# Relative-position attention on one core: PSUM banks moved from the transposes to the relative products, and one VectorE copy moved ahead of the additions

## The chip, the cores and the metric

The kernel runs on one core of a Trainium2 chip. The metric is the device time of one execution in microseconds (us). Lower is better.

## What is computed

A residual stream of 4 sequences of 512 tokens and width 128 passes four sublayers, each normalised before and after: rotary attention with 32 heads, two layers of local attention with a feed-forward, relative-position attention with 16 heads of depth 8, and a gated feed-forward. The change touches the third sublayer alone. Its core in the reference:

```python
AC = jnp.einsum('bhld,bhmd->bhlm', q + u_bias[None, :, None, :], k)
BD = jnp.einsum('bhld,hrd->bhlr', q + v_bias[None, :, None, :], r)
score = (AC + _rel_shift(BD)) / jnp.sqrt(jnp.float32(DEPTH))
attn = jax.nn.softmax(score, axis=-1)
out = jnp.einsum('bhlm,bhmd->bhld', attn, v)
```

`_rel_shift` moves row l of BD by a distance that depends on l, so that the relative term lines up with the keys.

## The kernel before

`relative_heads` holds the relative attention and the last feed-forward. A *step* n is one head of one sequence for one tile of 128 queries. There are 256 steps, worked in 128 *pairs* m of two steps. Each engine has an in-order queue, written out by hand as a loop over m, and semaphores tie the queues together. In iteration m the engines do these things:

- TensorE, in this order: the **relative products** (L1618) of steps 2m and 2m+1 for the first half of the 640 columns; the **content products** (L1631) of steps 2m-10 and 2m-9 for the first half of the 512 keys; the first **turn** (L1641), which is four 128x128 transposes of the exponentials of step 2m-14; the relative and content products of the second halves; the second turn, of step 2m-13. In four of every eight iterations the eight **value products** (L1653) follow. In every product of L1618 and L1631 a head takes 32 rows of the array, so two relative and two content products can stand in it side by side. I call the four together a burst.
- ScalarE: four copies (L1767) of relative products from PSUM to `BD`, each raising `bd_ev`, and two exponentials (L1774).
- SyncE: `BD` is written to a scratch tensor in HBM and read back into `Sx` with a skewed access pattern, which is the shift.
- VectorE: two **additions** (L1893), which add the content product in PSUM to `Sx`, and two **evacuations** (L1902), which copy a turned tile from PSUM to `PT` and raise `t_ev`. Twice in eight iterations a mask (L1883) is ahead of them.

PSUM has eight banks. Relative products use three of them in turn (`BDB = (0, 1, 7)`), content products two (2 and 3), turns two (4 and 5), value products one (6). A relative product k waits until ScalarE has copied product k-3 out; the turn of step n waits until VectorE has copied turn n-2 out; the first content product of a step waits until the addition of two steps before is done (`sx_done`).

Pairs 0 to 4 issue relative products alone, content products run from pair 5 to 132, turns from pair 7 to 134. From pair 128 there are no relative products, and the content products of both halves stand ahead of the first turn, so that the two turns stand side by side. Near pairs 47, 79 and 111 a sequence ends: ScalarE copies `oT` and `rsT` (L1849, L1852), and VectorE runs `finish` (L1913, L1917, L594 to L606, L1924) after its evacuations. After the last turns TensorE goes on with the feed-forward (L1694 and below).

Of the kernel before, what the change touches and what calls it, by code (L numbers as in the profile page):

```python
# [22 lines left out]
P = 128  # L23
B, N, D = 4, 512, 128
NT = N // P
# [592 lines left out]
HW = HC * P  # L618
# [844 lines left out]
def relative_heads(nc, s, X, ps, c, d, rw, out):  # L1463


    QUAD = RG * NT
# [4 lines left out]
    BUFS, SCRATCH = 3, 6  # L1471
    LAG, TLAG = 10, 14
# [6 lines left out]
    R = s.sb("R", [P, RW])  # L1479
# [7 lines left out]
    qv = s.sb("qv", [P, 2, N])  # L1487
    BD = s.sb("BD", [P, BUFS, 2, BW])
    Sx = s.sb("Sx", [P, SCRATCH, 2, N])
# [26 lines left out]
          "emb_ready emb_ev xvar xpow xn_done x_tr xT_done q_ready qu_ev qv_ev k_ready k_ev v_ready v_ev").split())  # L1516
    wr = s.sems(*(f"wr{k}" for k in range(BUFS)))
    rd = s.sems(*(f"rd{k}" for k in range(SCRATCH)))
    BDB, AC, TB, O = (0, 1, 7), 2, 4, 6
    HW = BW // 2  # L1520
    EB, XB, QB, KB = 0, (2, 3, 0, 1), (4, 5, 4, 5), (6, 7, 6, 7)
    SCALE = RD ** -0.5
# [1 line left out]
    has = lambda n: 0 <= n < STEPS  # L1524
# [7 lines left out]
    with nc.Block() as block:  # L1532
# [47 lines left out]
        def _(pe):  # L1580
# [26 lines left out]
            def relative(n, half, k):  # L1607
                b, r, lt, g = at(n)
                if k == 0:
                    pe.wait_ge(v_ev, B)  # L1610
                    pe.wait_ge(k_ev, B)
                if half == 0:
                    pe.wait_ge(qv_done, n // QUAD + 1)
                if k >= 3:
                    pe.wait_ge(bd_ev, k - 2)
                rows = slice(32 * g, 32 * g + 32)
                r0 = N - P - P * lt + HW * half
                nc.tensor.matmul(ps[:, BDB[k % 3], 0:HW], qv[rows, n // QUAD % 2, P * lt:P * lt + P], R[rows, r0:r0 + HW],  # L1618
                                 start=True, stop=True).then_inc(bd_ready, 1)

            def content(n, half):
# [13 lines left out]

            def turn(n):
                pe.wait_ge(exp_done, n + 1)
                if n >= 2:
                    pe.wait_ge(t_ev, n - 1)
                for j in range(NT):  # L1640
                    ins = nc.tensor.transpose(ps[:, TB + n % 2, P * j:P * j + P], Sx[:, n // 2 % SCRATCH, n % 2, P * j:P * j + P],  # L1641
                                              c["ident"][:])
                ins.then_inc(t_ready, 1)

# [81 lines left out]
            for m in range(END):  # L1726
# [18 lines left out]
                n = step(m)  # L1745
# [13 lines left out]
        def _(act):  # L1759
            def relative(m):  # L1760
                if m >= BUFS:
                    act.wait_ge(wr[m % BUFS], 16 * (m // BUFS))
                for half in range(2):
                    for j in range(2):
                        k = 4 * m + 2 * half + j
                        act.wait_ge(bd_ready, k + 1)
                        nc.scalar.copy(BD[:, m % BUFS, j, HW * half:HW * half + HW], ps[:, BDB[k % 3], 0:HW]).then_inc(bd_ev, 1)  # L1767

            def exps(n):
                b, r, lt, g = at(n)  # L1770
# [58 lines left out]
            for m in range(END):  # L1829
# [9 lines left out]
                n = step(m)  # L1839
# [15 lines left out]
        def _(v):  # L1855
# [40 lines left out]
            def evacuate(n):  # L1896
                b, r, lt, g = at(n)
                quad = n // QUAD
                v.wait_ge(t_ready, n + 1)
                if quad >= 2:  # L1900
                    v.wait_ge(pv_done, NT * (quad - 1))
                nc.vector.tensor_copy(PT[:, quad % 2, g, :, P * lt:P * lt + P],  # L1902
                                      ps[:, TB + n % 2, :].rearrange("p (j n) -> p j n", j=NT)).then_inc(t_ev, 1)

            def finish(b, part):
                if part == 0:
# [79 lines left out]
            for m in range(END):  # L1986
                if m % 8 == 6 and m // 8 + 1 < QUADS:
                    mask(qv, QV, m // 8 + 1, qv_done, bd_ready, 2 * QUAD)
                if m % 8 == 3 and m // 8 < QUADS:
                    mask(qu, QU, m // 8, qu_done, ac_ready, QUAD)  # L1990
                for j in range(2):
                    if has(2 * m + j - LAG):
                        add(2 * m + j - LAG)
                for j in range(2):
                    if has(2 * m + j - TLAG):
                        evacuate(2 * m + j - TLAG)
                n = step(m)
                if 0 <= n < TT:
                    hidden(n)
# [76 lines left out]
```

## Time and profile before

| | |
|---|---|
| median of three runs | 1724.38 us (1717.38, 1724.38, 1724.62) |
| profiled execution, its own time | 1718.2 us |
| its span, first to last instruction | 1716.4 us |
| busy in the span | TensorE 1497.0 us (87%), VectorE 1221.7, ScalarE 1127.6, GpSimd 440.3 |
| turns of L1641 | 1024 transposes, 1174.0 to 1651.5 us |
| relative products of L1618 | 1024 matmul records, 1151.2 to 1632.2 us |

The relative heads take about 500 us of the span. A row "PEld" is a weight load of TensorE, "PE" the matmul itself; the matmuls' ends are modelled, so the places of TensorE in time are best read from its weight loads. "Idle before" is the time in which the engine did nothing ahead of a row, with what ended it.

### The profile page before, as it was taken

The numbers are of one execution on the slowest core, as the hardware profiler recorded it, in microseconds if no ns is written. First come the engines' busy times: TensorE is split into PE (matmuls) and PEld (weight loads), VectorE is DVE, ScalarE is ACT, GpSimd is POOL, SyncE is SP. The second block draws the span as 40 slices with busy tenths as digits, with TensorE's granted clock in tenths as the row PEclk, the third lists the DMA queues.
The fourth block names the chain that finished last, engine by engine and source line by source line (L and its number), as shares of the span: only waits on it lengthen the run. The fifth ranks groups of instructions, "written<-read, shape, count | busy, mean of one in ns | idle before, by whom it ended". The sixth has DMA issues, their size and how long they took to land. (4 is left out here: it accounts for less than half of the span.)

```text
span 1716.4 us, 33972 instructions
## 1 busy us (share of the span) xinstructions
PE 1497.0 (87%) x11044; PEld 938.0 (55%) x11044; DVE 1221.7 (71%) x3703; ACT 1127.6 (66%) x2657; POOL 440.3 (26%) x442
## 2 busy tenths in 40 slices
PE   4688999989889874888888888779999999999996
PEld 2255555555555542466666666645554555555464
DVE  4377777777777755788877888643677777877755
ACT  1267676767767763567767767536788788787742
POOL 0333333333333304454444444220000000000001
PEclk9699999999999996899999999875999999999998
DMA  1677877777777734111001110018999899999920
GB/s 40 161 189 186 196 190 192 186 190 189 191 192 192 189 74 182 27 31 26 21 22 26 31 25 17 11 43 281 302 330 328 289 327 324 308 327 318 302 71 25
DMA packets 152845, 281.18 MB, mean 164 GB/s; under 512 B 25872, under 2 KB 29152, under 8 KB 152544
## 3 DMA queue, kind: packets, MB, share of 16 engines
q1 hardware_dynamic: 152672, 279.01, 56.2%
q8 instruction: 92, 1.51, 0.4%
q14 instruction: 81, 0.66, 0.1%
HBM read 148.03 MB, written 121.37 MB: 157 GB/s over the span
## 5 line engine op out<-in xcount | busy, mean ns | idle before, releaser
L519 ACT ACTIVATE a_Pm<-a_Pm,a_nm 128x272 f32<-128x272 f32 (+3 forms) x512 | 266.6, 570 | 165.2 <-DVE a_nm L441 165.0
L441 DVE CUSTOM_DVE_ANT_0 a_Pm<-ps,a_mask 128x272 f32<-128x272 f32 (+3 forms) x512 | 237.5, 502 | 89.5 <-PE ps L358 86.7
L1893 DVE CUSTOM_DVE_ANT_0 r_Sx<-ps,r_Sx 128x512 f32<-128x512 f32 x256 | 166.6, 688 | 146.4 <-PE ps L1631 145.9
L1767 ACT COPY r_BD<-ps 128x320 f32<-128x320 f32 x512 | 192.6, 425 | 91.2 <-PE ps L1618 86.5
L1618 PE MATMUL ps<-r_R,r_qv 32*128 32x320 f32 x1024 | 231.2, 514 | 1.5 <-ACT r_V L1798 0.8
L1631 PE MATMUL ps<-r_K,r_qu 32*128 32x256 f32 x1024 | 226.3, 445 | 2.9 <-DVE r_nb L1893 2.8
L358 PE MATMUL ps<-a_Kst,a_Qst 128*128 128x272 f32 (+4 forms) x640 | 203.0, 413 | 13.7 <-DMA a_Kst<-bounce 13.2
L1774 ACT ACTIVATE r_Sx<-r_Sx,r_nb 128x512 f32<-128x512 f32 x256 | 182.7, 715 | 19.1 <-DVE r_nb L1893 12.6
L358 PEld LDWEIGHTS ps<-a_Kst,a_Qst 128*128 128x128 f32 x640 | 114.0, 193 | 142.9 <-issue 65.6
L1641 PE MATMUL ps<-m_ident,r_Sx 128*128 128x128 f32 x1024 | 174.2, 296 | 0.0
L373 PE MATMUL ps<-m_ident,a_Pm 128*128 128x128 f32 x1280 | 170.6, 278 | 1.9 <-ACT a_Pm L519 1.2
L1641 PEld LDWEIGHTS ps<-m_ident,r_Sx 128*128 128x128 f32 x1024 | 112.8, 146 | 105.1 <-issue 98.6
L1902 DVE COPY r_PT<-ps 128x512 f32<-128x512 f32 x256 | 164.3, 683 | 1.7 <-PE ps L1641 1.7
L373 PEld LDWEIGHTS ps<-m_ident,a_Pm 128*128 128x128 f32 x1280 | 145.5, 142 | 20.2 <-ACT a_Pm L519 10.3
L343 PE MATMUL ps<-a_xnT,a_W 128*128 128x512 f32 x256 | 146.2, 655 | 11.5 <-DVE a_rot L431 6.0
L1618 PEld LDWEIGHTS ps<-r_R,r_qv 32*128 32x128 f32 x1024 | 94.0, 196 | 89.5 <-issue 65.1
L602 POOL TENSOR_TENSOR r_n_rstd<-r_n_mv,m_mhalf 128x4 f32<-128x4 f32 x4 | 4.1, 1014 | 467.3 <-DVE r_n_mv L599 467.3
L526 ACT COPY a_PT<-ps 128x384 f32<-128x384 f32 (+1 forms) x256 | 120.7, 520 | 0.3 <-PE ps L373 0.3
L431 DVE SCALAR_TENSOR_TENSOR a_rot<-ps,a_bias,a_tab 128x512 f32<-128x512 f32 x128 | 96.0, 750 | 34.1 <-PE ps L343 29.1
L1631 PEld LDWEIGHTS ps<-r_K,r_qu 32*128 32x128 f32 x1024 | 103.3, 193 | 29.5 <-issue 25.3
L958 PE MATMUL ps<-f_wqkv,f_hT 128*128 128x512 f32 x192 | 103.2, 679 | 3.0 <-DVE f_R L1242 1.7
L1194 POOL TENSOR_TENSOR f_R<-f_R 128x1024 f32<-128x1024 f32 x32 | 75.3, 2354 | 106.4 <-DVE f_R L1242 106.4
(204 smaller groups left out, 2689.8 us busy)
## 6 DMA issues: line engine op xcount, KB each, us to landing
spill<-r_BD SPq DMA_DIRECT2D x128, 640.0 KB, 4.3
r_Sx<-spill SPq DMA_DIRECT2D x128, 512.0 KB, 5.2
a_Kst<-bounce SPq DMA_DIRECT2D x128, 264.0 KB, 4.8
a_Qst<-bounce SPq DMA_DIRECT2D x128, 256.0 KB, 4.5
bounce<-a_kh SPq DMA_DIRECT2D x32, 264.0 KB, 3.5
bounce<-a_kl SPq DMA_DIRECT2D x32, 264.0 KB, 4.1
bounce<-a_qh SPq DMA_DIRECT2D x32, 256.0 KB, 5.7
bounce<-a_ql SPq DMA_DIRECT2D x32, 256.0 KB, 6.0
```

The lines of the kernel that those rows point to most:

```text
L343: nc.tensor.matmul(ps[:, PJ, :], W[:, buf(st), n % 4, :], xnT[:, b * N:(b + 1) * N], start=True, stop=True)\
L358: ins = nc.tensor.matmul(S[:, lo:lo + w], q[:, h, i, P * qt:P * qt + P], k[:, h, i, at:at + w], start=True, stop=True)
L373: ins = nc.tensor.transpose(ps[:, TB + k, P * j:P * j + P], Pm[:, u % 2, qt, at:at + P], c["ident"][:])
L441: nc.vector.tensor_tensor_reduce(out=Pm[:, u % 2, qt, 0:w], in0=S[:, S_of[qt]:S_of[qt] + w], in1=mask[:, N + AV - w:N + AV], scale=-SCALE, ...
L519: nc.scalar.activation(row, row, ACT.Exp, scale=-1.0, bias=nm[:, u % 2, qt:qt + 1]).then_inc(exp_done, 1)
L1618: nc.tensor.matmul(ps[:, BDB[k % 3], 0:HW], qv[rows, n // QUAD % 2, P * lt:P * lt + P], R[rows, r0:r0 + HW], start=True, stop=True).then_i ...
L1631: ins = nc.tensor.matmul(ps[:, AC + n % 2, cols], qu[rows, n // QUAD % 2, P * lt:P * lt + P], K[rows, b, cols], start=True, stop=True)
L1641: ins = nc.tensor.transpose(ps[:, TB + n % 2, P * j:P * j + P], Sx[:, n // 2 % SCRATCH, n % 2, P * j:P * j + P], c["ident"][:])
L1767: nc.scalar.copy(BD[:, m % BUFS, j, HW * half:HW * half + HW], ps[:, BDB[k % 3], 0:HW]).then_inc(bd_ev, 1)
L1774: nc.scalar.activation(row, row, ACT.Exp, scale=-1.0, bias=nb[:, n % 8:n % 8 + 1], accum_out=sums[:, b % 2, lt, h:h + 1]).then_inc(exp_don ...
L1893: nc.vector.tensor_tensor_reduce(out=row, in0=ps[:, AC + n % 2, :], in1=row, scale=-SCALE, scalar=-BIG, op0=ALU.add, op1=ALU.min, accum_ou ...
L1902: nc.vector.tensor_copy(PT[:, quad % 2, g, :, P * lt:P * lt + P], ps[:, TB + n % 2, :].rearrange("p (j n) -> p j n", j=NT)).then_inc(t_ev, 1)
```

## The change

The two turns of a pair now share bank 4, and bank 5 goes to the relative products, which take four banks in turn. So a relative product waits for the copy of product k-4, and a turn waits for the evacuation of the turn just before it. On VectorE the first evacuation of an iteration is moved ahead of the two additions; the second stays behind them.

```diff
-    BDB, AC, TB, O = (0, 1, 7), 2, 4, 6
+    BDB, AC, TB, O = (0, 1, 7, 5), 2, 4, 6
...
-                if k >= 3:
-                    pe.wait_ge(bd_ev, k - 2)
+                if k >= 4:
+                    pe.wait_ge(bd_ev, k - 3)
...
-                nc.tensor.matmul(ps[:, BDB[k % 3], 0:HW], qv[rows, n // QUAD % 2, P * lt:P * lt + P], R[rows, r0:r0 + HW],
+                nc.tensor.matmul(ps[:, BDB[k % 4], 0:HW], qv[rows, n // QUAD % 2, P * lt:P * lt + P], R[rows, r0:r0 + HW],
...
-                if n >= 2:
-                    pe.wait_ge(t_ev, n - 1)
+                if n >= 1:
+                    pe.wait_ge(t_ev, n)
                 for j in range(NT):
-                    ins = nc.tensor.transpose(ps[:, TB + n % 2, P * j:P * j + P], Sx[:, n // 2 % SCRATCH, n % 2, P * j:P * j + P],
+                    ins = nc.tensor.transpose(ps[:, TB, P * j:P * j + P], Sx[:, n // 2 % SCRATCH, n % 2, P * j:P * j + P],
...
-                        nc.scalar.copy(BD[:, m % BUFS, j, HW * half:HW * half + HW], ps[:, BDB[k % 3], 0:HW]).then_inc(bd_ev, 1)
+                        nc.scalar.copy(BD[:, m % BUFS, j, HW * half:HW * half + HW], ps[:, BDB[k % 4], 0:HW]).then_inc(bd_ev, 1)
...
-                                      ps[:, TB + n % 2, :].rearrange("p (j n) -> p j n", j=NT)).then_inc(t_ev, 1)
+                                      ps[:, TB, :].rearrange("p (j n) -> p j n", j=NT)).then_inc(t_ev, 1)
...
+                if has(2 * m - TLAG):
+                    evacuate(2 * m - TLAG)
                 for j in range(2):
                     if has(2 * m + j - LAG):
                         add(2 * m + j - LAG)
-                for j in range(2):
-                    if has(2 * m + j - TLAG):
-                        evacuate(2 * m + j - TLAG)
+                if has(2 * m + 1 - TLAG):
+                    evacuate(2 * m + 1 - TLAG)
```

VectorE's queue where the evacuations begin, before (`r_Sx,r_nb<-ps,r_Sx` is an addition and the next row its accumulator's read, `r_PT<-ps` an evacuation):

```order
L1893 ISA r_Sx,r_nb<-ps,r_Sx 128x512
L1893 ISA r_nb 128x1
L1893 ISA r_Sx,r_nb<-ps,r_Sx 128x512
L1893 ISA r_nb 128x1
L1893 ISA r_Sx,r_nb<-ps,r_Sx 128x512
L1893 ISA r_nb 128x1
L1902 COPY r_PT<-ps 128x4x128 x2
L1893 ISA r_Sx,r_nb<-ps,r_Sx 128x512
L1893 ISA r_nb 128x1
```

The same place now:

```order
L1893 ISA r_Sx,r_nb<-ps,r_Sx 128x512
L1893 ISA r_nb 128x1
L1902 COPY r_PT<-ps 128x4x128
L1893 ISA r_Sx,r_nb<-ps,r_Sx 128x512
L1893 ISA r_nb 128x1
L1893 ISA r_Sx,r_nb<-ps,r_Sx 128x512
L1893 ISA r_nb 128x1
L1902 COPY r_PT<-ps 128x4x128 x2
```

One evacuation has moved up over two additions. From then on the rows read "two evacuations, two additions" in both queues, but before the two evacuations belong to one iteration, and now to two: the second of iteration m and the first of m+1.

At the end of the additions VectorE had this before:

```order
L1893 ISA r_Sx,r_nb<-ps,r_Sx 128x512
L1893 ISA r_nb 128x1
L1893 ISA r_Sx,r_nb<-ps,r_Sx 128x512
L1893 ISA r_nb 128x1
L1902 COPY r_PT<-ps 128x4x128 x6
L1951 TENSOR_TENSOR r_BD<-ps,r_BD 128x384 x2
```

and has this now:

```order
L1893 ISA r_Sx,r_nb<-ps,r_Sx 128x512
L1893 ISA r_nb 128x1
L1893 ISA r_Sx,r_nb<-ps,r_Sx 128x512
L1893 ISA r_nb 128x1
L1902 COPY r_PT<-ps 128x4x128 x5
L1951 TENSOR_TENSOR r_BD<-ps,r_BD 128x384 x2
```

One evacuation fewer is left behind the last addition. TensorE's queue is the same row for row; one iteration of it, with the semaphores that each row waits for, in which `r_bd_ev` and `r_t_ev` now stand for other counts:

```order
L1618 MATMUL ps<-r_R,r_qv 128x320 [waits r_bd_ev,r_qv_done] x2
L1631 MATMUL ps<-r_K,r_qu 128x256 [waits r_sx_done,r_qu_done] x2
L1641 MATMUL ps<-m_ident,r_Sx 128x128 [waits r_t_ev,r_exp_done]
L1641 MATMUL ps<-m_ident,r_Sx 128x128 x3
L1618 MATMUL ps<-r_R,r_qv 128x320 [waits r_bd_ev] x2
L1631 MATMUL ps<-r_K,r_qu 128x256 x2
L1641 MATMUL ps<-m_ident,r_Sx 128x128 [waits r_t_ev,r_exp_done]
L1641 MATMUL ps<-m_ident,r_Sx 128x128 x3
```

Nothing moved here; between the two turns stands one burst.

## Rows read from the trace of the kernel before

**Rows 1.** Busy time by stretch: half clock at 1160 us, full at 1280 us

```profile
1160.00:1200.00 40.00, 39.26 (x172) 23.27 (x171) 15.97 (x40) 25.86 (x70) 0.00 (x0) 0.50 0.83 283
1280.00:1320.00 40.00, 40.00 (x311) 20.83 (x312) 29.07 (x70) 33.21 (x94) 0.00 (x0) 1.00 0.99 329
```

**Rows 2.** The relative products' line: idle of TensorE's loads before it, times

```profile
  ACT r_BD L1767: 22.7, 117
```

**Rows 3.** Weight loads in a pair with value products: start, length, idle

```profile
1292.72 0.42 PEld L1641 LDWEIGHTS ps<-m_ident,r_Sx 128*128 128x128 f32 x4 [0.42 <-issue]
1293.31 0.23 PEld L1618 LDWEIGHTS ps<-r_R,r_qv 32*128 32x128 f32 x2 [0.17 <-ACT r_BD L1767]
...
1294.09 0.42 PEld L1641 LDWEIGHTS ps<-m_ident,r_Sx 128*128 128x128 f32 x4 [0.42 <-issue]
...
1296.41 0.20 PEld L1641 LDWEIGHTS ps<-m_ident,r_Sx 128*128 128x128 f32 x2 [0.42 <-issue]
```

**Rows 4.** TensorE without value products: a turn's matmuls (PE), weight loads (PEld)

```profile
1303.67 0.65 PE L1641 MATMUL ps<-m_ident,r_Sx 128*128 128x128 f32 x4
...
1304.25 0.19 PEld L1618 LDWEIGHTS ps<-r_R,r_qv 32*128 32x128 f32 x2 [0.17 <-ACT r_BD L1767]
...
1305.58 0.35 PEld L1618 LDWEIGHTS ps<-r_R,r_qv 32*128 32x128 f32 x4 [0.17 <-issue]
...
1306.60 0.29 PEld L1631 LDWEIGHTS ps<-r_K,r_qu 32*128 32x128 f32 x2 [0.32 <-issue]
1307.23 0.20 PEld L1641 LDWEIGHTS ps<-m_ident,r_Sx 128*128 128x128 f32 x2 [0.33 <-issue]
```

**Rows 5.** VectorE in the same pair as Rows 4

```profile
1305.80 0.69 DVE L1893 CUSTOM_DVE_ANT_0 r_Sx<-ps,r_Sx 128x512 f32<-128x512 f32 x1
1306.41 0.08 DVE L1893 DVE_READ_ACCUMULATOR2_ANT r_nb<- 128x1 f32 x1
1306.41 1.28 DVE L1902 COPY r_PT<-ps 128x512 f32<-128x512 f32 x2
```

**Rows 6.** A turn's matmuls, and an evacuation that had waited for them

```profile
1648.36 0.60 PE L1641 MATMUL ps<-m_ident,r_Sx 128*128 128x128 f32 x4
1649.00 0.69 DVE L1902 COPY r_PT<-ps 128x512 f32<-128x512 f32 x1 [0.55 <-PE ps L1641]
```

**Rows 7.** The last pairs: TensorE's weight loads, and one addition of VectorE

```profile
1635.50 0.86 PEld L1641 LDWEIGHTS ps<-m_ident,r_Sx 128*128 128x128 f32 x8 [0.33 <-ACT r_Sx L1774]
...
1637.92 0.86 PEld L1641 LDWEIGHTS ps<-m_ident,r_Sx 128*128 128x128 f32 x8 [0.33 <-ACT r_Sx L1774]
...
1642.76 0.86 PEld L1641 LDWEIGHTS ps<-m_ident,r_Sx 128*128 128x128 f32 x8 [0.33 <-ACT r_Sx L1774]
...
1645.84 0.86 PEld L1641 LDWEIGHTS ps<-m_ident,r_Sx 128*128 128x128 f32 x8 [0.33 <-issue]
...
1636.06 0.69 DVE L1893 CUSTOM_DVE_ANT_0 r_Sx<-ps,r_Sx 128x512 f32<-128x512 f32 x1
```

**Rows 8.** Weight loads at a sequence's end, beside ScalarE's copy of `oT`

```profile
1329.06 0.42 PEld L1641 LDWEIGHTS ps<-m_ident,r_Sx 128*128 128x128 f32 x4 [0.42 <-issue]
...
1330.72 0.42 PEld L1641 LDWEIGHTS ps<-m_ident,r_Sx 128*128 128x128 f32 x4 [0.42 <-issue]
```

**Rows 9.** VectorE after a sequence's end: the addition behind `finish` and a mask

```profile
1468.67 0.68 DVE L1893 CUSTOM_DVE_ANT_0 r_Sx<-ps,r_Sx 128x512 f32<-128x512 f32 x1
```

**Rows 10.** Weight loads in the same pair as Rows 9

```profile
1466.14 0.42 PEld L1641 LDWEIGHTS ps<-m_ident,r_Sx 128*128 128x128 f32 x4 [0.33 <-issue]
...
1470.71 0.42 PEld L1641 LDWEIGHTS ps<-m_ident,r_Sx 128*128 128x128 f32 x4 [0.33 <-issue]
```

**Rows 11.** Weight loads at half clock: the start, and two later turns

```profile
1169.87 0.28 PEld L1618 LDWEIGHTS ps<-r_R,r_qv 32*128 32x128 f32 x1 [1.62 <-ACT r_BD L1767]
...
1179.13 0.71 PEld L1641 LDWEIGHTS ps<-m_ident,r_Sx 128*128 128x128 f32 x4 [0.65 <-ACT r_Sx L1774]
...
1181.55 0.29 PEld L1641 LDWEIGHTS ps<-m_ident,r_Sx 128*128 128x128 f32 x2 [0.85 <-issue]
```

## The prediction, written before the changed kernel ran

> **What bounds the kernel now.** I read the busy shares by stretch first. At full clock TensorE is busy for all of a 40 us stretch, VectorE for 29 of 40 and ScalarE for 33 of 40 [rows 1], so TensorE's queue paces the relative heads. Then I read the waits of the relative products' line, because the change lengthens that line's leash. Before its loads TensorE is put down as idle for 22.7 us, in 117 places, until ScalarE's copy [rows 2]. That looks like what the fourth bank can win. The timeline of the weight loads says otherwise. The gap is 0.17 us at 1304.25, where the copy is named, and the same 0.17 us at 1305.58, where no copy is [rows 4]; it is what lies between a turn and any relative product. The copy only adds what lies above it: the loads of [rows 3] span 0.23 us where those of [rows 4] span 0.19, so about 0.05 us.
>
> The reader should see two kinds of pair. With value products a pair takes 1296.41 - 1292.72 = 3.69 us, and TensorE goes from one thing to the next: 0.59 us from turn to burst, a burst of 0.74 (1305.58 - 0.59 is the second turn's load, less 1304.25 [rows 4]), 0.05 for the copy, 0.59 again, and 1.72 for the value products and the other burst, of which 0.98 are the value products'. Whatever delays it is paid. Without, a pair takes 1307.23 - 1303.67 = 3.56 us, and a loop paces it: the two additions, the content product that waits for the second one (the load at 1306.60, 0.11 us behind the accumulator's read that ends at 1306.49 [rows 5]), the first turn at 1307.23, the burst, the additions again. There TensorE has slack between the second turn and 1306.60. Of every eight pairs four are of each kind.
>
> **What the fourth bank gives.** In steady pairs with value products, 0.05 us each. At a sequence's end ScalarE's extra copies delay the burst: the turns stand 1330.72 - 1329.06 = 1.66 us apart [rows 8] instead of 1.32 (1304.99 - 1303.67 [rows 4]) to 1.37 [rows 3], and the pair behind has the like once more. I take 0.3 + 0.4 us for three ends: -2.1 us. At the start one relative product waits 1.62 us for a copy that stands behind two exponentials [rows 11]; with a fourth bank it needn't. The bounds are 0 (something else is late next, the scratch read for one) and -3; I take -2.4 us.
>
> **What the single turn bank costs.** The second turn now needs the evacuation of the first. From the first turn's load to the second's there must lie: the turn's four matmuls, 0.65 us [rows 4]; from their end to VectorE's start 0.04 us (1648.96 to 1649.00) [rows 6]; the copy, 0.68 us (from 0.69 [rows 6]); and the way back to TensorE. That last the trace doesn't show for this wait, for the banks were always free. The nearest row is 0.11 us from VectorE's accumulator read to the content load [rows 4, 5]; its lower end is 0.05, if the wait costs TensorE no separate step. I take 0.12, since a turn waits for two semaphores as that content load does. The sum is 1.49 to 1.50 us, where now 1.37 lie between the turns [rows 3]. The move ahead of the additions is what keeps it this short: VectorE is free by then, as both additions wait for the burst that is still to come.
>
> - Pairs with value products. +0.13 us each, and +0.17 in the first of each four (whose turns stand 1.32 us apart, as in the other kind). That is net of the 0.05 above. Of the 56 such pairs up to pair 126, three stand at a sequence's end; 53 remain, 11 of them first ones: 42 x 0.13 + 11 x 0.17 = +7.4 us.
> - Pairs without. The second turn and the relative products behind it start 0.17 us later, but the content product still waits for the second addition, so nothing is paid. The first turn needs the evacuation that starts behind the second addition: 1306.41 + 0.68 + 0.12 = 1307.21, against 1307.23 now [rows 4, 5]. It fits by 0.02 us. 0.
> - Pairs at half clock (seven of them before 1209 us; the clock from 1160 to 1200 us is 0.50, that is 1.2 GHz [rows 1]). The turns stand 1181.55 - 1179.13 = 2.42 us apart [rows 11], more than the new chain of some 2.0. 0.
> - The last pairs, from 128. The two turns stand side by side there: eight loads in 0.86 us, the second turn 0.39 us behind the first [rows 7]. The period is 2.42 us, VectorE's four operations. Now the loop is: addition to first turn, 1637.92 - 1636.06 = 1.86 us [rows 7]; turn, 0.65 + 0.04; evacuation, 0.60 and first addition, 0.61 (both by their spacing, two copies in 1.28, the next row 0.61 behind an addition [rows 5]). That makes 3.76 us, 1.34 more, for pairs 128, 129 and 130. Pair 131 has value products and took 1645.84 - 1642.76 = 3.08 us [rows 7]; the turns move from 0.39 to 1.50 apart, +1.11. Pairs 132 to 134 have no loop through additions and pay about 1.1 each. 4.0 + 1.1 + 3.3 = +8.4 us. The feed-forward's first matmuls stand behind these turns in TensorE's queue, so all of it reaches the end.
> - Sequence ends, pairs 50 and 51, 82 and 83, 114 and 115. VectorE runs `finish` and a mask and comes to the addition only at 1468.67 [rows 9], while the first turn is at 1466.14 [rows 10]. Now the evacuation stands there first: it starts at 1468.67, plus the 0.6 us by which the pair before has shifted the same way, and ends its round trip 0.8 us later. The second turn comes to about 1470.07 instead of 1467.47; behind it stand a gap and value products (0.59 + 0.98 us) and a burst of 0.74. The next first turn comes at 1472.38, not 1470.71 [rows 10]: +1.7 us. The others were at half clock in part and give some 1.5: together +4.8 us.
>
> **Sum.** 7.4 + 8.4 + 4.8 - 2.1 - 2.4 = +16.1 us. The profiled execution took 1718.2 us itself, near the lower of the three runs; two of them lie at 1724.5, so its median is 1724.4. From the profiled one the sum gives 1734, from the median 1740.5. I forecast **1738 us**.
>
> **The clock, as a rival.** The granted clock stays at half for the whole of 1160 to 1200 us though TensorE is busy 39 of 40 us [rows 1], and the pairs are longer there. The change puts an idle stretch of 0.9 us between the turns of each of the last pairs, and longer ones at the sequence ends. The Trainium skill ("TensorE: Matmul & The Clock Gate", "A second HAM failure mode: psum-queue depth-cycling") tells of a kernel whose clock went back and forth because it paused between groups of matmuls while it cycled through PSUM banks. By that page the change would lose clock on top. The trace so far bears it out in part only: the gaps of 0.33 and 0.42 us in every pair left the clock at 1.00 [rows 1]. Worked out from rows, a half-clock pair has 2.42 us between its turns for 1.37, so if the last seven pairs or the ends went to half clock, each pair would lose 1 to 1.5 us: +7 to +12 on the sum, 1745 to 1752 us.
>
> **Other rivals.**
> - *Much of it is covered* (no change): the way back costs 0.05 us, and the start gains all of 3 us while the sequence ends cost half. 53 x 0.07 = 3.7 us less, 2.4 less at the ends, 0.6 less at the start: +9 us, 1728 to 1733 us. For it: the margin is hundredths. Against it: the last pairs alone cost 8.
> - *The copies were the bound* (faster): if the 0.17 us in front of the relative products is ScalarE's and not the array's, the 22.7 us of [rows 2] come back, over 128 pairs, and outweigh the 16 + 4.5: about 1718 us less a little, 1710 to 1717. It decides if the load behind a turn comes at less than 0.1 us. Against it: TensorE shows the same 0.17 us in front of loads that no copy released. Scratch traffic would also cap a gain: the DMA engines are 0.99 busy [rows 1].
>
> **Chances.** Forecast 0.64, clock 0.14, covered 0.17, copies were the bound 0.05. What a measurement of this kernel can tell from no change is about 0.5%, here 8.6 us. The forecast is +0.7 to +0.9% and lies beyond it nearly always; the covered case lies within. Range 1727 to 1750 us: it leaves out the faster rival and the far half of the clock rival. Faster 0.05, same 0.19, slower 0.76.
>
> **What the new profile would show.** Turns 1.50 us apart in every full-clock pair; pairs with value products at 3.82 us, the others still at 3.56; turns 1.50 apart and periods near 3.8 in the last pairs, whose turns end some 16 us later; ScalarE's copy gone as a releaser of the relative products. I would be wrong if turns stay at 1.37, or if the pairs without value products change in length.

## The result, and the profile after

Over 20 executions of each, taken in turn on the same chips, the changed kernel's median is **1730.82 us** (1723.83 to 1753.6) and that of the kernel before **1716.47 us** (1710.45 to 1728.09). The ratio is **1.0089 [1.0067, 1.0111]**: slower by 0.9%, some 14 us, as forecast. It leaves out the one slow run, that of 1753.6 us. 1730.8 lies in the range, 7.2 us below the forecast. Of these 7.2 us, 5.4 come from where I started: 1738 less the sum of 16.1 is 1721.9, and the kernel before took 1716.5. The other 1.8 are the sum's, 16.1 us for a difference of the medians of 14.35.

The profiled execution of after took 1725.3 us and spans 1723.5, 7.1 us more than before's. Two single executions don't give the difference, for the time at half clock differs between executions of one kernel. So I took the span apart at weight loads that both traces have (a turn's first load, by pair):

| stretch (us) | before | after | half clock in it |
|---|---|---|---|
| first relative product to first turn (pair 7) | 22.77 | 18.56 | |
| pairs 7 to 18 | 53.51 | 45.45 | ended at 1208.6, now at 1179.3, so the difference is mostly the clock's |
| 53 pairs with value products at full clock | 194.9 | 202.6 | |
| a pair without (median) | 3.563 | 3.562 | |
| sequence ends, five pairs from 47, 79, 111 | 22.95, 20.77, 22.89 | 20.64, 22.06, 22.43 | all but 20.77 and 20.64 hold some half clock |
| first turn of pair 128 to last turn | 15.64 | 29.48 | none in before, 17.1 in after |
| last turn to feed-forward | 2.02 | 1.97 | |

The timeline of the weight loads in a pair with value products, to compare with [rows 3]:

```profile
1282.95 0.42 PEld L1641 LDWEIGHTS ps<-m_ident,r_Sx 128*128 128x128 f32 x4 [0.42 <-ACT r_Sx L1774]
1283.54 0.19 PEld L1618 LDWEIGHTS ps<-r_R,r_qv 32*128 32x128 f32 x2 [0.17 <-issue]
...
1284.45 0.42 PEld L1641 LDWEIGHTS ps<-m_ident,r_Sx 128*128 128x128 f32 x4 [0.60 <-issue]
1285.04 0.16 PEld L1653 LDWEIGHTS ps<-r_PT,r_Vm 128*32 128x32 f32 x8 [0.17 <-issue]
...
1286.77 0.14 PEld L1641 LDWEIGHTS ps<-m_ident,r_Sx 128*128 128x128 f32 x1 [0.42 <-ACT r_Sx L1774]
```

The turns stand 1.50 us apart (1284.45 - 1282.95), 1.37 before, and the pair takes 3.82 (1286.77 - 1282.95), 3.69 before. The load behind the first turn spans 0.19 us where it was 0.23: the fourth bank has taken out the last bit of ScalarE's copy (with three banks and one for the turns, experiment 2, it spans 0.23 again). And a loop that wasn't there paces the second turn. VectorE in the same pair:

```profile
1283.65 0.69 DVE L1902 COPY r_PT<-ps 128x512 f32<-128x512 f32 x1 [1.09 <-PE ps L1641]
1284.46 0.69 DVE L1893 CUSTOM_DVE_ANT_0 r_Sx<-ps,r_Sx 128x512 f32<-128x512 f32 x1
...
1285.69 0.69 DVE L1902 COPY r_PT<-ps 128x512 f32<-128x512 f32 x1
```

The first evacuation starts 0.70 us behind the turn's first load and the second turn's load comes 0.80 us behind that start. VectorE has waited 1.09 us for the turn, so its queue is not what is late. A pair without value products:

```profile
1294.16 0.42 PEld L1641 LDWEIGHTS ps<-m_ident,r_Sx 128*128 128x128 f32 x4 [0.33 <-issue]
...
1295.66 0.42 PEld L1641 LDWEIGHTS ps<-m_ident,r_Sx 128*128 128x128 f32 x4 [0.60 <-issue]
...
1297.10 0.29 PEld L1631 LDWEIGHTS ps<-r_K,r_qu 32*128 32x128 f32 x2 [0.16 <-issue]
1297.72 0.20 PEld L1641 LDWEIGHTS ps<-m_ident,r_Sx 128*128 128x128 f32 x2 [0.33 <-issue]
```

Here too the turns are 1.50 us apart, and the pair still takes 3.56 (1297.72 - 1294.16). The delay has gone into the slack ahead of the content load, whose idle time is 0.16 us for 0.32 in [rows 4]. What the relative products' loads wait for, to compare with [rows 2]:

```profile
  issue: 69.3, 149
  ACT r_BD L1767: 18.5, 97
```

With a whole bank more, ScalarE's copy is still named 97 times for 18.5 us. Outside the start that idle time is not a wait that can be won. At the start it partly was. These are TensorE's waits for the copy up to the first turn, in before (1151 to 1175 us) and then in after:

```profile
PEld ps L1618 <- ACT r_BD L1767: 3.4, 6, 1.6
PEld ps L1618 <- ACT r_BD L1767: 0.2, 1, 0.2
```

So 3.2 of the 4.2 us by which the sum has fallen lie there.

The last pairs, where [rows 7] had turns side by side:

```profile
1630.45 0.42 PEld L1641 LDWEIGHTS ps<-m_ident,r_Sx 128*128 128x128 f32 x4 [0.33 <-ACT r_Sx L1774]
1631.96 0.42 PEld L1641 LDWEIGHTS ps<-m_ident,r_Sx 128*128 128x128 f32 x4 [1.08 <-issue]
...
1635.10 0.71 PEld L1641 LDWEIGHTS ps<-m_ident,r_Sx 128*128 128x128 f32 x4 [0.65 <-issue]
1637.06 0.71 PEld L1641 LDWEIGHTS ps<-m_ident,r_Sx 128*128 128x128 f32 x4 [1.25 <-issue]
...
1640.27 0.71 PEld L1641 LDWEIGHTS ps<-m_ident,r_Sx 128*128 128x128 f32 x4 [0.65 <-issue]
```

The first turns are 4.64 and 5.17 us apart where they were 2.42, and four loads last 0.71 us, not 0.42: this is half clock. Busy time by stretch (TensorE, its loads, VectorE, ScalarE, GpSimd; then granted clock, DMA share, GB/s), a steady one and the last pairs:

```profile
1280.00:1320.00 40.00, 38.46 (x316) 18.85 (x312) 30.04 (x70) 32.04 (x93) 0.00 (x0) 1.00 0.97 315
1633.00:1650.00 17.00, 14.38 (x56) 8.75 (x54) 8.46 (x21) 5.57 (x16) 0.00 (x0) 0.51 0.14 44
```

In the steady stretch TensorE is no longer busy for all of the 40 us of [rows 1], yet keeps its clock. In the last pairs it is at 1.2 GHz. The page's groups name the new loop: VectorE's evacuations wait 113 us for the turns, and the turns wait for the evacuations.

```profile
L1902 DVE COPY r_PT<-ps 128x512 f32<-128x512 f32 x256 | 176.3, 689 | 113.4 <-PE ps L1641 113.0
...
L1641 PE MATMUL ps<-m_ident,r_Sx 128*128 128x128 f32 x1024 | 169.5, 290 | 29.0 <-DVE r_PT L1902 13.4
```

### The profile page after: what moved, and what is told of

The parts are those of the page before. It is cut to its first block and busy times, and to the rows that moved or that the text cites. A ratio compares the mean times of both kernels' runs of the same rounds, so it can differ in the third digit from the quotient of the medians.

```text
span 1723.5 us, 33973 instructions
## 1 busy us (share of the span) xinstructions
PE 1472.1 (85%) x11044; PEld 919.3 (53%) x11044; DVE 1232.0 (71%) x3703; ACT 1126.4 (65%) x2657; POOL 440.8 (26%) x442
## 5 line engine op out<-in xcount | busy, mean ns | idle before, releaser
L1902 DVE COPY r_PT<-ps 128x512 f32<-128x512 f32 x256 | 176.3, 689 | 113.4 <-PE ps L1641 113.0
L1631 PE MATMUL ps<-r_K,r_qu 32*128 32x256 f32 x1024 | 219.7, 438 | 0.2 <-DVE r_nb L1893 0.2
L1618 PE MATMUL ps<-r_R,r_qv 32*128 32x320 f32 x1024 | 215.0, 499 | 3.3 <-ACT r_BD L1767 2.4
L1641 PE MATMUL ps<-m_ident,r_Sx 128*128 128x128 f32 x1024 | 169.5, 290 | 29.0 <-DVE r_PT L1902 13.4
L373 PEld LDWEIGHTS ps<-m_ident,a_Pm 128*128 128x128 f32 x1280 | 145.3, 142 | 20.1 <-ACT a_Pm L519 10.1
L1618 PEld LDWEIGHTS ps<-r_R,r_qv 32*128 32x128 f32 x1024 | 85.4, 191 | 87.4 <-issue 69.3
```

What stands on the lines that cost most here:

```text
L373: ins = nc.tensor.transpose(ps[:, TB + k, P * j:P * j + P], Pm[:, u % 2, qt, at:at + P], c["ident"][:])
L1618: nc.tensor.matmul(ps[:, BDB[k % 4], 0:HW], qv[rows, n // QUAD % 2, P * lt:P * lt + P], R[rows, r0:r0 + HW], start=True, stop=True).then_i ...
L1631: ins = nc.tensor.matmul(ps[:, AC + n % 2, cols], qu[rows, n // QUAD % 2, P * lt:P * lt + P], K[rows, b, cols], start=True, stop=True)
L1641: ins = nc.tensor.transpose(ps[:, TB, P * j:P * j + P], Sx[:, n // 2 % SCRATCH, n % 2, P * j:P * j + P], c["ident"][:])
```

## The experiments

Every ratio is to the kernel before, run beside it on the same chip, with its 95% interval. Its median was 1719.62 us over 29 runs beside the first four experiments and 1716.15 over 29 beside the last four.

### 1. The move on VectorE alone

The three relative banks and two turn banks of before, with VectorE's new order:

```diff
+                if has(2 * m - TLAG):
+                    evacuate(2 * m - TLAG)
                 for j in range(2):
                     if has(2 * m + j - LAG):
                         add(2 * m + j - LAG)
-                for j in range(2):
-                    if has(2 * m + j - TLAG):
-                        evacuate(2 * m + j - TLAG)
+                if has(2 * m + 1 - TLAG):
+                    evacuate(2 * m + 1 - TLAG)
```

> The banks of before (three relative, two for the turns), with only VectorE's first evacuation moved ahead of the additions. If the single turn bank is what costs in the pairs with value products, they are back at 3.69 us, and the others at 3.56. The move alone still makes the loop of the last pairs (addition, content product, turn, evacuation, addition): 3.77 us for pairs 128 to 131 where before had 2.42 and 3.09, so about 5 us over before at full clock, ratio 1.003. If instead the move is what slows the pairs (VectorE late for the additions), the pairs with value products stay near 3.82 us and the ratio is 1.008.

Median 1722.76 us over 12 runs, ratio 1.0006 [0.9969, 1.0044]. Pairs with value products take 3.684 us, as before. Weight loads of the turns in one:

```profile
1282.92 0.42 PEld L1641 LDWEIGHTS ps<-m_ident,r_Sx 128*128 128x128 f32 x4 [0.42 <-issue]
...
1284.28 0.42 PEld L1641 LDWEIGHTS ps<-m_ident,r_Sx 128*128 128x128 f32 x4 [0.43 <-issue]
...
1286.60 0.42 PEld L1641 LDWEIGHTS ps<-m_ident,r_Sx 128*128 128x128 f32 x4 [0.43 <-issue]
```

They are 1.36 us apart. So the steady pairs owe nothing to the move; it is the single bank that costs there. The last pairs are another matter. From pair 128's first turn to the last turn they took 25.77 us, with periods of 4.72, 5.18, 5.18 and 4.96 at half clock, although the turns had two banks. The turns of the first two of them:

```profile
1623.28 0.86 PEld L1641 LDWEIGHTS ps<-m_ident,r_Sx 128*128 128x128 f32 x8 [0.33 <-ACT r_Sx L1774]
...
1628.00 1.57 PEld L1641 LDWEIGHTS ps<-m_ident,r_Sx 128*128 128x128 f32 x8 [0.65 <-issue]
```

Eight loads stand side by side, yet the next pair comes 4.72 us later (1628.00 - 1623.28), 2.42 in [rows 7]. The move alone makes the long loop there: it puts an evacuation between the turn and the additions that the next turn hangs on. The times don't confirm the size: this trace has 10.1 us more in the last pairs than before's, and the ratio's interval reaches up to 1.0044 only, 7.6 us. How much of the 10.1 us other executions pay, above all for the clock, is not shown.

### 2. The fourth bank taken back

The changed kernel with three relative banks again, and one bank for the turns:

```diff
-    BDB, AC, TB, O = (0, 1, 7, 5), 2, 4, 6
+    BDB, AC, TB, O = (0, 1, 7), 2, 4, 6
...
-                if k >= 4:
-                    pe.wait_ge(bd_ev, k - 3)
+                if k >= 3:
+                    pe.wait_ge(bd_ev, k - 2)
```

> The changed kernel with the fourth relative bank taken away again (three relative banks, one turn bank, VectorE's new order; bank 5 lies idle). If the single turn bank hides the copies' wait, the pairs with value products stay at 3.82 us, and the fourth bank is worth only the start (turn 14 comes 22.8 us behind the first relative product, as before, for 18.6 in the changed kernel) and 0.4 us at each sequence's end: 5 us over the changed kernel, ratio to before 1.012. If the copies' wait of the profile (22.7 us) was real, it comes back: ratio 1.02.

Median 1748.99 us over 6 runs, ratio 1.0128 [1.0065, 1.0191]. The steady pairs are those of the changed kernel within 0.001 us, 3.823 and 3.563:

```profile
1302.73 0.42 PEld L1641 LDWEIGHTS ps<-m_ident,r_Sx 128*128 128x128 f32 x4 [0.42 <-ACT r_Sx L1774]
...
1304.24 0.42 PEld L1641 LDWEIGHTS ps<-m_ident,r_Sx 128*128 128x128 f32 x4 [0.56 <-issue]
...
1306.56 0.42 PEld L1641 LDWEIGHTS ps<-m_ident,r_Sx 128*128 128x128 f32 x4 [0.42 <-ACT r_Sx L1774]
```

In steady pairs the fourth bank is worth nothing once the turns have one: the 0.05 us that it saves behind a turn lies in the shadow of the evacuation. From the first relative product to the first turn this kernel needs 22.71 us, the changed one 18.56: there the bank is worth 4.2 us. (The three traces with three banks at the start have 22.71 to 22.78 us, the seven with four 18.03 to 19.79, so the gain is 3 to 4.7 us.) At the ends it gives 0.4 us in the one pair of ends without half clock (21.03 against 20.64; the others are 22.83 and 22.80 against 22.06 and 22.43). The profiled execution had half clock for 64.9 us at the start and for 30.7 us in the last pairs, and its own time was 1753.66 us, 4.7 above the median.

### 3. Two banks and the old order for the last pairs

The changed kernel, in which the turns use banks 4 and 5 again from pair 128 on (bank 5 is free by then), and VectorE adds before it evacuates there:

```diff
+    LATE = 2 * PAIRS - TLAG
+    tb = lambda n: TB + n % 2 if n >= LATE else TB
...
+                if n == LATE + 1:
+                    pe.wait_ge(bd_ev, 4 * PAIRS)
                 if n >= 1:
-                    pe.wait_ge(t_ev, n)
+                    pe.wait_ge(t_ev, n if n <= LATE else n - 1)
...
+                early = m < PAIRS
-                if has(2 * m - TLAG):
+                if early and has(2 * m - TLAG):
...
-                if has(2 * m + 1 - TLAG):
-                    evacuate(2 * m + 1 - TLAG)
+                for j in range(early, 2):
+                    if has(2 * m + j - TLAG):
+                        evacuate(2 * m + j - TLAG)
```

> The changed kernel up to pair 127; from pair 128, where no relative products are left, the turns take banks 4 and 5 in turn again and VectorE adds first. If the last pairs cost 8.4 us at full clock and some 5 more where the clock falls there, the last pairs take 2.42 us again, the clock stays full, and the ratio to before is 1.001 to 1.003. If the last pairs were not on the path to the end, nothing changes from the changed kernel (1.009).

Median 1724.97 us over 12 runs, ratio 1.0017 [0.998, 1.0055]. The last pairs take 15.47 us in all. Weight loads and the busy time of a stretch of them:

```profile
1636.42 0.86 PEld L1645 LDWEIGHTS ps<-m_ident,r_Sx 128*128 128x128 f32 x8 [0.33 <-ACT r_Sx L1778]
...
1638.99 0.86 PEld L1645 LDWEIGHTS ps<-m_ident,r_Sx 128*128 128x128 f32 x8 [0.33 <-ACT r_Sx L1778]
```
```profile
1634.00:1650.00 16.00, 16.00 (x119) 10.62 (x118) 13.48 (x32) 8.62 (x24) 0.00 (x0) 1.00 0.31 97
```

The turns are side by side again, TensorE is busy throughout and at full clock. The value pairs keep their 3.822 us. So the last pairs' cost, the loop's and the clock's, reaches the end of the program, and what is left by the sum is the value pairs' +7.7 us less the start's 4, 1.002 as a ratio.

### 4. The idle time of the last pairs filled

Is it the idle time that costs the clock? The changed kernel does extra work here: in pairs 128 to 131, six transposes of the identity behind the first turn, into a bank that nobody uses then. It changes no result.

```diff
+            def fill(m):
+                if m == PAIRS:
+                    pe.wait_ge(bd_ev, 4 * PAIRS)
+                for j in range(6):
+                    nc.tensor.transpose(ps[:, BDB[0], P * (j % 4):P * (j % 4) + P], c["ident"][:], c["ident"][:])
...
                         turn(2 * m + half - TLAG)
+                    if half == 0 and PAIRS <= m < PAIRS + 4:
+                        fill(m)
```

> The changed kernel with six further transposes of the identity (into a relative bank that is no longer used) behind the first turn of pairs 128 to 131, where TensorE would wait 0.9 us for the evacuation; they are extra work that changes no result. If the idle stretches are what drops the clock in the last pairs, it stays at full there, pairs 128 to 130 take 3.77 us and not 5.17, and the mean time is about 4 us below the changed kernel (1.006). If the clock falls for another reason, 5.17 us remain and the time is that of the changed kernel or a little more.

Median 1723.97 us over 12 runs, ratio 1.0043 [1.001, 1.0076]. Weight loads of the last pairs, then their busy time:

```profile
1633.20 0.42 PEld L1641 LDWEIGHTS ps<-m_ident,r_Sx 128*128 128x128 f32 x4 [0.33 <-ACT r_Sx L1782]
1633.59 0.69 PEld L1649 LDWEIGHTS ps<-m_ident 128*128 128x128 f32 x6
1634.70 0.42 PEld L1641 LDWEIGHTS ps<-m_ident,r_Sx 128*128 128x128 f32 x4 [0.43 <-issue]
...
1636.97 0.42 PEld L1641 LDWEIGHTS ps<-m_ident,r_Sx 128*128 128x128 f32 x4 [0.33 <-ACT r_Sx L1782]
```
```profile
1633.00:1650.00 17.00, 15.46 (x102) 10.88 (x100) 10.67 (x26) 6.08 (x16) 0.00 (x0) 1.00 0.27 87
```

The clock stays at full in this trace, and the loop shows itself bare. The period is 3.77 us (1636.97 - 1633.20), where the prediction's sum gave 3.76. From first to last turn it is 24.03 us: 8.4 more than before's 15.64, which was the forecast of this term. The remaining 5.5 us of the changed kernel (29.48 - 24.03) are the clock's. More work made the last pairs 5.5 us shorter. That it made the kernel faster, 1.0043 for 1.0089, is likely and not shown: the two ratios were not taken side by side, and their intervals just overlap. The runs lie closer together, 1721 to 1735 us for 1724 to 1754.

### 5. The banks without the move

The changed kernel's banks, with VectorE's old order (both additions, then both evacuations), so that the second turn waits for an evacuation that stands behind additions of content products that TensorE hasn't finished:

```diff
-                if has(2 * m - TLAG):
-                    evacuate(2 * m - TLAG)
                 for j in range(2):
                     if has(2 * m + j - LAG):
                         add(2 * m + j - LAG)
-                if has(2 * m + 1 - TLAG):
-                    evacuate(2 * m + 1 - TLAG)
+                for j in range(2):
+                    if has(2 * m + j - TLAG):
+                        evacuate(2 * m + j - TLAG)
```

> The changed kernel's banks (four relative, one for the turns) with VectorE's old order, both additions ahead of both evacuations. If the single turn bank is only bearable because of the move, the second turn comes 3.5 us behind the first (the additions start 1.5 us behind it, two of them take 1.2, then the copy and the way back 0.8), pairs take about 5.0 us without value products and 5.85 with them, and the time is some 200 us over before (about 1920 us). If the order hardly matters because VectorE has idle time, the turns stay 1.50 us apart and the time is that of the changed kernel.

One run: 2141.39 us, a quarter more. Weight loads of two pairs without value products at half clock, and busy time over 400 us:

```profile
1352.52 0.71 PEld L1641 LDWEIGHTS ps<-m_ident,r_Sx 128*128 128x128 f32 x4 [0.85 <-issue]
...
1357.15 0.72 PEld L1641 LDWEIGHTS ps<-m_ident,r_Sx 128*128 128x128 f32 x4 [3.07 <-ACT r_Sx L1774]
...
1359.56 0.71 PEld L1641 LDWEIGHTS ps<-m_ident,r_Sx 128*128 128x128 f32 x4 [0.85 <-issue]
```
```profile
1200.00:1600.00 400.00, 277.60 (x1560) 128.61 (x1558) 159.10 (x384) 171.53 (x457) 2.22 (x2) 0.64 0.49 167
```

The wait is the expected one, 3.54 us between turns at full clock and 4.63 (1357.15 - 1352.52) at half, and pairs without value products take 7.04 us (1359.56 - 1352.52) at half. The time was off by 220 us, because I had costed it at full clock only: with TensorE busy 277.6 of 400 us the granted clock is 0.64. The 13 steady pairs with value products that lie wholly at full clock have a median of 5.86 us, where I had said 5.85. The 5.0 us for the others can't be checked, as none of them lies wholly at full clock. The single bank is bearable only through the move.

### 6. The start's gain without its price

The kernel before, in which bank 5 serves the relative products for pairs 0 to 6, before the turns need it, and the turns afterwards:

```diff
-    BDB, AC, TB, O = (0, 1, 7), 2, 4, 6
+    AC, TB, O = 2, 4, 6
+    EARLY = 4 * (TLAG // 2)
+    bdb = [(0, 1, 7, 5)[k % 4] if k < EARLY else (0, 1, 7)[k % 3] for k in range(2 * STEPS)]
+    user = [max((i for i in range(max(0, k - 8), k) if bdb[i] == bdb[k]), default=-1) for k in range(2 * STEPS)]
...
-                if k >= 3:
-                    pe.wait_ge(bd_ev, k - 2)
+                if user[k] >= 0:
+                    pe.wait_ge(bd_ev, user[k] + 1)
...
                 pe.wait_ge(exp_done, n + 1)
+                if n == 1:
+                    pe.wait_ge(bd_ev, EARLY)
```

> The kernel before with one thing added: for pairs 0 to 6, before the first turn needs bank 5, the relative products use it as a fourth bank. All else, VectorE's order too, as before. If the fourth bank's gain lies in the start alone, turn 14 comes 18 to 20 us behind the first relative product (22.8 before), pairs stay at 3.69 and 3.56, the last ones at 2.42, and the time is 4 us less: ratio 0.9975. If the start is paid back by a later wait for the scratch reads, nothing changes.

Median 1713.21 us over 12 runs, ratio 0.9981 [0.9946, 1.0016], which can't be told from no change. The trace can tell: from the first relative product to the first turn it takes 18.92 us, not 22.77, while steady pairs (3.686 and 3.564 us) and last pairs (15.64) are those of before. A gain of 3.9 us is 0.2% and lies below what the times resolve. The clock at the start is not always the same, either: this profiled execution had it at half for 81.9 us.

### 7. The value products spread over all pairs

If TensorE is the bound in pairs with value products and a loop with slack in the others, moving work from the one to the other should pay. To experiment 6 this adds: for 11 of the 16 groups of value products, each product is cut in two by queries, and the halves are spread over all eight pairs; ScalarE's copies of `oT` and `rsT` move in between its relative copies.

```diff
+    spread = lambda quad: quad % RG > 0 and quad < QUADS - 1
...
-                if 0 <= quad < QUADS and kt < NT:
+                if 0 <= quad < QUADS and kt < NT and not spread(quad):
                     values(quad, kt)
+                quad, part = (m - VLAG + 4) // 8, (m - VLAG + 4) % 8
+                if 0 <= quad < QUADS and spread(quad):
+                    values(quad, part // 2, slice(N // 2 * (part % 2), N // 2 * (part % 2) + N // 2), part % 2 == 1)
...
+                    for b in range(B - 1):
+                        if half and 1 <= m - last_slice(b) <= 2:
+                            leave_heads(b, m - last_slice(b) - 1)
```

> As e7_start_four; besides, the value products of eleven of the sixteen quads are cut in halves of 256 queries and spread over eight pairs, where whole ones stood in four of eight, and ScalarE's two copies at a sequence's end stand between its relative copies of the two halves. If pairs with value products are paced by TensorE's queue and the others by the additions' loop with slack in TensorE, all pairs of these quads take 3.56 us, 5.4 us less, and the ends lose 0.7 us each, 2.1 less: ratio 0.993. If the scratch traffic caps the pairs at about 3.6 us, less comes.

Median 1709.53 us over 12 runs, ratio 0.9948 [0.9907, 0.999]. Both kinds of pair now have a median of 3.563 us. The sum over the 53 value pairs, 190.6 us, falls by 4.3: 13 of them belong to groups that were left whole and still take 3.64 to 3.69 us, and of the other 40 two are longer (3.67 and 3.70). The 5.4 us forecast counted 44 pairs at the full difference; 40 of them are among the 53, and the first of each four had only 0.08 us to gain. Among the pairs that had no value products before, three are longer, 3.73, 3.98 and 6.51 us. In the longest ScalarE waits for the scratch write, and the clock is at half for 3.4 us; experiment 8 has no such pair:

```profile
1306.63 1.08 ACT L1788 COPY r_BD<-ps 128x320 f32<-128x320 f32 x3 [1.66 <-DMA spill<-r_BD]
```

### 8. `finish` in smaller parts

The sequence ends were still 20.71, 22.25 and 20.66 us for five pairs. To experiment 7 this adds: `finish` in six parts, one in each pair, in place of four.

```diff
                     for t in range(NT):
                         nc.vector.tensor_tensor(yb[:, t, :], ps[:, O, P * t:P * t + P], bo[:], ALU.add).then_inc(y_done, 1)
+                elif part == 3:
                     v.wait_ge(y_done, NT * (b + 1))
-                    nrm.variance(nc, link, yb, EPS).then_inc(var_, 1)
-                else:
+                    for t in range(NT):
+                        link.add(nc.vector.bn_stats(nrm.st[:, t, :], yb[:, t, :]))
+                elif part == 4:
...
-                    if 2 <= m - last_slice(b) <= 4:
-                        finish(b, m - last_slice(b) - 1)
+                    past = m - last_slice(b)
+                    if b < B - 1 and 2 <= past <= 7:
+                        finish(b, past - 1)
```

> As e8_values_spread; besides, VectorE's work at a sequence's end is cut into six parts of under 1.2 us, one per pair, which fit behind its evacuations. If the additions wait for that work (pairs 50 and 51 take 4.8 and 4.6 us), both go back to about 3.6, 2 us less at each of three ends, and the half clock that follows the stall goes too, up to 2 us each: ratio 0.987 to 0.990. If the values' wait for the output bank sets those pairs, only half of it comes.

Median **1706.01 us** over 12 runs (1692.88 to 1710.08), ratio **0.9935 [0.9902, 0.9968]**: the lowest of all, 0.65% below the kernel before. The ends take 17.90, 17.89 and 17.90 us, 9.9 us less in sum than in experiment 7, the half clock behind them included. The two medians lie 3.5 us apart, and the intervals overlap, so this last step is shown by the traces and not by the times. Turns at the first of them, then 40 and 300 us of busy time:

```profile
1327.19 0.42 PEld L1647 LDWEIGHTS ps<-m_ident,r_Sx 128*128 128x128 f32 x4 [0.33 <-issue]
...
1330.75 0.42 PEld L1647 LDWEIGHTS ps<-m_ident,r_Sx 128*128 128x128 f32 x4 [0.33 <-issue]
...
1334.31 0.42 PEld L1647 LDWEIGHTS ps<-m_ident,r_Sx 128*128 128x128 f32 x4 [0.33 <-issue]
```
```profile
1280.00:1320.00 40.00, 40.00 (x360) 21.34 (x357) 29.63 (x73) 33.19 (x95) 0.00 (x0) 1.00 0.98 333
1300.00:1600.00 300.00, 300.00 (x2632) 160.45 (x2633) 239.45 (x624) 249.55 (x689) 6.08 (x6) 1.00 0.98 331
```

One pair is like the next, through the sequence's end. TensorE has no idle time in 300 us and keeps full clock throughout. I forecast a ratio of 0.987 to 0.990, and the times give less: the interval reaches down only to 0.9902.

## Why the prediction was right, point by point

- **What bounds the kernel.** Right. But for 3.2 us at the start, the 22.7 us of [rows 2] were no stock to draw on. With the fourth bank the load behind a turn still comes at 0.17 us, and the copy is still named in 97 places. So my own sign for it, "ScalarE's copy gone as a releaser of the relative products", was wrong while the reason was right. The profile names whoever raised the semaphore last, even where the wait was over and the gap is what always lies there. "The copies were the bound" is out.
- **Value pairs, +7.4 us.** +7.7 measured, the median 3.822 us for 3.686. (The forecast's own terms, 42 x 0.13 + 11 x 0.17, make 7.33, not 7.4.) The way back from VectorE to TensorE, which no row of before showed, makes the turns stand 1.50 us apart as the sum had it. Experiments 1 and 2 give all of it to the single turn bank.
- **Other pairs, 0.** Measured 0, with the turns 1.50 us apart there too. The pairs at half clock near the start, also put at 0, have 2.41 us between their turns as before.
- **The start, -2.4 us.** The mechanism was right, the size off: -4.2. I had counted the one wait in [rows 11], 1.62 us, and bounded the gain at -3, where the waits for the copy up to the first turn were six and summed to 3.4 us. Where the rest of the 4.2 us comes from is not shown. Experiment 2 shows that it is the fourth bank's, and experiment 6 that it doesn't need the turns' bank. After it the scratch write is the next late thing, as ScalarE's row of the changed kernel shows:

```profile
1164.39 1.41 ACT L1767 COPY r_BD<-ps 128x320 f32<-128x320 f32 x4 [2.08 <-DMA spill<-r_BD]
```

- **The last pairs, +8.4 us.** +13.8 measured, and both parts are separated: experiment 4 shows the loop alone at +8.4, and the clock makes the rest. Experiment 1 corrects the picture in one point: it is the move, more than the bank, that makes the first four of these pairs long. They take 20.0 us with the move alone and 20.9 in the changed kernel, both mostly at half clock, and 10.4 before. Periods near 3.8 us, which I had named as a sign, are seen only where the clock stays at full, in experiment 4.
- **Sequence ends, +4.8 and -2.1 us.** This step failed. Only the ends without half clock can be compared, 20.77 us before and 20.64 after: -0.1, not +0.9 an end. For the second turn behind `finish` I wrote that the evacuation "starts at 1468.67, plus the 0.6 us by which the pair before has shifted the same way". VectorE's rows of the changed kernel at the same place of another sequence:

```profile
1333.08 0.69 DVE L1902 COPY r_PT<-ps 128x512 f32<-128x512 f32 x1
1333.68 0.68 DVE L1893 CUSTOM_DVE_ANT_0 r_Sx<-ps,r_Sx 128x512 f32<-128x512 f32 x1
...
1337.65 0.68 DVE L1902 COPY r_PT<-ps 128x512 f32<-128x512 f32 x1
1338.26 0.68 DVE L1893 CUSTOM_DVE_ANT_0 r_Sx<-ps,r_Sx 128x512 f32<-128x512 f32 x1
```

  From the first addition of one pair to the first of the next are 4.58 us (1338.26 - 1333.68). Between them stand the second addition, one evacuation behind it, the rest of `finish`, a mask and one evacuation ahead, which is the same work as before, when both evacuations stood behind the additions. It took 4.58 us before, too (the addition of [rows 9] at 1468.67, the first one of the pair ahead at 1464.09). So the addition isn't later, and the evacuation starts 0.6 us *before* it, not at its time. I counted the moved evacuation twice, 1.2 us in all. TensorE's rows agree:

```profile
1331.14 0.42 PEld L1641 LDWEIGHTS ps<-m_ident,r_Sx 128*128 128x128 f32 x4 [0.42 <-issue]
...
1333.88 0.42 PEld L1641 LDWEIGHTS ps<-m_ident,r_Sx 128*128 128x128 f32 x4 [1.84 <-issue]
...
1338.45 0.42 PEld L1641 LDWEIGHTS ps<-m_ident,r_Sx 128*128 128x128 f32 x4 [1.83 <-issue]
1340.78 0.42 PEld L1641 LDWEIGHTS ps<-m_ident,r_Sx 128*128 128x128 f32 x4 [0.42 <-ACT r_Sx L1774]
```

  The second turn does wait for the evacuation, 2.74 us behind the first (1333.88 - 1331.14), and its load comes 0.80 us behind the evacuation's start, as costed. But the pair that I put at +1.7 us takes 5.05, not 4.57 [rows 10], +0.5, and the four ahead of it gain 0.6.
- **The clock.** The rival at 0.14 came true in one of its places. The last pairs went to half clock for 17.1 us in the changed kernel, 17.1 in experiment 1 and 30.7 in experiment 2, all three with the idle stretches; not in before, and not in experiments 3 and 4, where they are gone or filled. The Trainium skill ("TensorE: Matmul & The Clock Gate", "A second HAM failure mode: psum-queue depth-cycling") tells of a TensorE that pauses between groups of matmuls as it cycles through PSUM banks, and whose clock goes back and forth for it. Here the trace agrees for the last pairs, where the clock went down once, and not for the steady ones, whose gaps of up to 0.60 us left the clock at 1.00. Nor is a long gap enough by itself: at the first sequence end the changed kernel's loads had gaps of 1.84 and 1.83 us in two pairs that follow each other, and the clock stayed at full; the half clock near the ends (6.8 us behind each of two ends before, 3.4 and 6.8 us in the changed kernel) is in both kernels, and only experiment 8 is without it.

**The sum.** -4.2 + 7.7 - 0.4 (three ends at -0.13) + 13.8 = +16.9 us by the traces, against +14.35 by the medians, whose interval is 11.5 to 19.1 (0.0067 and 0.0111 of 1716). The forecast of +16.1 came out near it in part by luck: the sequence ends were 3.1 us too dear, the start gained 1.8 us more, and the clock's 5.5 us were not in it.

What stays open: why the half clock at the start lasts 20.5 us in one execution and 81.9 in another. No experiment here bears on it. That half clock goes with the spread of the times is seen in the runs: in the 29 of the kernel before beside the last four experiments the mean granted clock is 0.950 in the fastest (1705.98 us) and 0.929 in the slowest (1729.73 us). Where in those runs it fell isn't recorded.

## What to carry to other kernels

Before you give an engine a buffer more, look whether the same gap stands ahead of loads that the supposed releaser didn't release; if so, the "wait" is the engine's own. A buffer taken from another stage costs a whole round trip (work, copy, and the way back twice), and it is paid where no slack covers it, above all in the ramp-down, where the pairs are shortest. When an operation is moved in a queue, compare what stands between two fixed points of the queue before and after: in a loop it is often the same work, and only what hangs on the moved operation changes. What won here, 0.65% in experiment 8, was levelling: every pair the same work, even at a sequence's end, with the fourth bank at the start.

## What the runs showed of the hardware

- In the last pairs TensorE went from 2.4 to 1.2 GHz in all three traces whose new loop left it idle: the gap ahead of its loads was 1.08 us just before the fall in the changed kernel and 1.25 us in experiment 1. Six transposes of the identity in the idle time, 0.69 us of loads, kept it at 2.4 GHz in experiment 4, so transposes work as filler. Gaps of 1.84 and 1.83 us in two pairs at a sequence's end left it at 2.4 GHz.
- A wait that costs time at full clock can cost more through the clock: with TensorE busy 277.6 of 400 us the mean clock was 0.64, and the kernel took 2141 us where I had reckoned with some 1920.
- The time at half clock behind the start of the relative heads was 20.5, 23.9, 41.0, 54.6, 64.9 and 81.9 us in the ten profiled executions, of kernels that do nearly the same there.
